# Pauses counted in whole scans, chains placed block by block, and the last layer norm, FFN and store by pairs of tiles

### What does this kernel compute?

```python
x = x + 0.5 * ffn(layernorm(x))        # per group g: (h @ W1[g].T + b1[g]) @ W2[g].T + b2[g]
x = x + ssm(layernorm(x))
x = x + 0.5 * ffn(layernorm(x))

def ssm(x):                            # 512 channels, 16 states each
    x_in, z = split(x @ Wi.T + bi)
    u = silu(causal_conv4(x_in) + conv_b)
    dt = softplus(x_in[..., :32] @ Wdt.T + bdt)
    A = -exp(A_log)
    h = h * exp(dt * A) + dt * Bm * u  # one step in time, for each channel and state
    y = sum_n(h * Cm)
    return (y * silu(z)) @ Wo.T + bo + x * Dv.mean()
```

### Which lines change?

- Pauses (`REST`, `SHIFT`, `WAIT`) are counted in time of whole scans: in the two blocks that are split, where a scan is half as long, they take twice as many steps. `WAIT`, the pause ahead of the part of a normalising step that VectorE does, is 6 in place of 4.
- `PLAN`, `DTS` and `PROJ` hold a place for every block or part of tokens in place of one for all; `dts(1)` and `proj(1)` have places of their own. `RATE` is 240 in place of 200, and `SENDS` gives the replication of dt*u other scans.
- A skip step (four tiles on GpSimd) is given out tile by tile.
- The last layer norm (23), the FFNs behind it and the last store go by pairs of tiles, joined with the last output projections in one list written out by hand. The transposed tiles of norm 23 go to XT in place of XF.

```diff
-RATE, STORE = 200, 100
+RATE, STORE = 240, 100
...
-PLAN = {"outs": (0, 2), "back0": (0, 11), "back1": (1, 1), "x0": (0, 0), "first0": (0, 10), "front0": (0, 1),
-        "x1": (0, 0), "first1": (0, 1), "front1": (0, 10), "ln0": (1, 1), "ln1": (2, 1), "merge0": (2, 6),
-        "merge1": (0, 14), "outs3": (1, 4), "skips": (3, 11)}
-DTS, PROJ = -21, -25
-
-SENDS, LATE = {9: (0, 1), 12: (2,), 14: (3,)}, {14: (0, 1, 2), 15: (3,)}
+PLAN = {"outs": ((2, 8), (7, 6), (12, 5)), "back0": ((2, 13), (7, 2), (11, 7)),
+        "back1": ((3, 10), (10, 3), (13, 10)), "x0": ((0, 10), (4, 1), (7, 15)),
+        "first0": ((0, 10),), "front0": ((0, 6), (3, 14), (7, 1)),
+        "x1": ((0, 0), (2, 10), (6, 10)), "first1": ((0, 0),),
+        "front1": ((0, 1), (4, 13), (8, 13)), "ln0": ((1, 8), (4, 10), (9, 15)),
+        "ln1": ((0, 15), (6, 1), (9, 8)), "merge0": ((2, 4), (7, 1)),
+        "merge1": ((0, 8), (3, 0)), "outs3": ((13, 8),),
+        "dts1": ((0, 11),), "proj1": ((0, 8),),
+        "skips": ((3, 9), (6, 0), (10, 5))}
+
+DTS, PROJ = (-21, -22, -21, -21), (-23, -25, -27, -25)
+
+SENDS, LATE = {8: (0,), 9: (1,), 15: (2, 3)}, {14: (0, 1, 2), 15: (3,)}
 HREST = 2, 0, 3
 WARM = 3
 REST = 4
 SHIFT = 2
-WAIT = 4
+WAIT = 6
...
     left = [0, 0]
+    pace = [2]
...
+    def rest_for(slots):
+
+        left = 2 * slots
+        while left > 0:
+            yield 0
+            left -= pace[0]
...
-        for _ in range(REST if g >= 2 else 0):
-            yield 0
+        yield from rest_for(REST if g >= 2 else 0)
...
-        for _ in range(0 if early(c) else WAIT):
-            yield 0
+        yield from rest_for(0 if early(c) else WAIT)
         if c == 22:
             yield from after(("scan", len(UNITS) - 1))
         do("vnorm", c)
...
     def skips(it):
         yield from after(("xtc", 6 * it + 2, 1), ("xtc", 6 * it + 3, 1))
         for hf in range(2):
-            do("skip", 6 * it + 2 + hf)
-            yield 0
+            for i in range(4):
+                do("skip", 6 * it + 2 + hf, i)
+                yield 0
...
     def begin(k, s):
 
-        it, r = divmod(k, 4)
         for first, chain in ((DTS, dts), (PROJ, proj)):
-            ko = (16 * k + s - first) // 16
-            if 1 < ko < 16 and (s - first) % 16 == 0:
-                yield chain(ko)
-            if (k, s) == (0, 8):
-                yield chain(1)
-        if it:
-            if PLAN["outs"] == (r, s):
+            for ko in range(2, 16):
+                if 16 * k + s == 16 * ko + first[ko % 4]:
+                    yield chain(ko)
+        if (k, s) in PLAN["dts1"]:
+            yield dts(1)
+        if (k, s) in PLAN["proj1"]:
+            yield proj(1)
...
+        for it in range(NIT):
+            if (k, s) in PLAN["outs"][it - 1:it]:
...
             needs[outs(3, 1, 0, 2)] = 0
-            needs[back(3, 0)] = 0
+            needs[norm(22)] = 0
         if (k, p, s) == (15, 1, 7):
             until("sq", 22)
         for n in range(2):
             left[n] = min(max(left[n], -STORE) + RATE, STORE)
+        pace[0] = 1 if k in SPLIT else 2
         step(k < 2)
         slot = now
     until("vnorm", 22)
     do("red", len(UNITS) - 4)
     until("xtc", 22, 1)
     do("yz", 15, 1)
-    run(outs(3, 1, 2, 4))
-    a = back(3, 1)
-    next(a)
-    until("store", 6)
-    run(a)
+    step(True)
+    assert not needs
+
+    for pr in (2, 3):
+        do("opa", 3, 1, pr)
+        do("opm", 3, 1, pr)
+    for pr in range(2):
+        do("op", 3, 1, 2 + pr)
+        do("sq", 23, pr)
+    for pr in range(2):
+        for part in ("vvar", "rstd", "vsr", "voff", "vnorm"):
+            do(part, 23, pr)
+        do("fm", 3, 1, 0, pr)
+        do("ffn", 3, 1, 0, pr)
+        do("xt", 23, pr)
+        do("xtc", 23, pr)
+    do("store", 6)
+    for pr in range(2):
+        do("fm", 3, 1, 1, pr)
+        do("ffn", 3, 1, 1, pr)
+        do("store", 7, pr)
     do("end")
...
+                    g, *part = a
+                    pairs = part or (0, 1)
+                    for pr in pairs:
                         e.wait_ge("ffn", g // 2, 1, g % 2, pr)
-                    ov = out[512 * g:512 * g + 512, :].rearrange("(i p) d -> p i d", p=P)
-                    eng.dma_start(ov, X[:, g % NX, :, :]).then_inc(sems[DMA["store"](g)], 16)
+                    tiles = slice(2 * pairs[0], 2 * pairs[-1] + 2)
+                    ov = out[512 * g:512 * g + 512, :].rearrange("(i p) d -> p i d", p=P)[:, tiles, :]
+                    eng.dma_start(ov, X[:, g % NX, tiles, :]).then_inc(sems[DMA["store"](g)], 16)
...
+                    if c == 23:
+                        e.wait_ge("xim", 15, 1)
+                        e.wait_ge("zm", 15, 1)
+                        eng.activation(XT[:, :, 256 * j:256 * j + 256],
+                                       bank("xt", c, j).rearrange("p (j n) -> p j n", j=2), ACT.Copy).then_inc(sems["xtc"])
+                        return
```

More of the change, by code:

```diff
@@ L26 @@
     "wa": lambda n: f"wa{n % NW}",
-    "store": lambda g: f"store{g % 2}",
+    "store": lambda g, pr=0: f"store{g % 2}",
     "repd": lambda k, q, p: f"repd{q}" + "h" * p,
@@ L324, in dts @@
         do("dtl", k, 0)
-        for _ in range(REST):
-            yield 0
+        yield from rest_for(REST)
         do("dt", k, 0)
@@ L343, in proj @@
         do("sh", k)
-        for _ in range(SHIFT):
-            yield 0
+        yield from rest_for(SHIFT)
         yield from after(("repw", k - 1, 3, passes(k - 1) - 1))
@@ L438, in outs @@
                 yield from after(("yz", *gated(last, pr)))
-                yield from after(("skip", 6 * it + 2 + pr // 2))
+                yield from after(("skip", 6 * it + 2 + pr // 2, 2 * (pr % 2) + 1))
                 yield 1
@@ L450, in begin @@
     def begin(k, s):
-        it, r = divmod(k, 4)
         for first, chain in ((DTS, dts), (PROJ, proj)):
-            ko = (16 * k + s - first) // 16
-            if 1 < ko < 16 and (s - first) % 16 == 0:
-                yield chain(ko)
-            if (k, s) == (0, 8):
-                yield chain(1)
-        if it:
-            if PLAN["outs"] == (r, s):
-                yield outs(it - 1, 1)
[L462 to L465, removed]
@@ L466, in begin @@
-        if it + 1 < NIT:
+            for ko in range(2, 16):
[7 more added lines that the diff above has]
+            if (k, s) in PLAN["outs"][it - 1:it]:
+                yield outs(it - 1, 1)
             for hf in range(2):
-                if PLAN[f"x{hf}"] == (r, s):
+                if (k, s) in PLAN[f"back{hf}"][it - 1:it]:
+                    yield back(it - 1, hf)
+            for hf in range(2):
+                if (k, s) in PLAN[f"x{hf}"][it:it + 1]:
@@ L469, in begin @@
                     yield load(2 * it + 2 + hf)
-                if PLAN[f"front{hf}"] == (r, s):
+                if (k, s) in PLAN[f"front{hf}"][it:it + 1]:
                     yield front(it + 1, hf)
             for hf in range(2):
-                if PLAN[f"ln{hf}"] == (r, s):
+                if (k, s) in PLAN[f"ln{hf}"][it:it + 1]:
                     yield norm(6 * it + 8 + hf)
[L475 to L479, removed]
@@ L480, in begin @@
-        if PLAN["skips"] == (r, s):
-            if it + 1 < NIT:
+            for hf in range(2):
+                if (k, s) in PLAN[f"first{hf}"][it:it + 1]:
+                    yield merge(2 + hf)
+                if (k, s) in PLAN[f"merge{hf}"][it:it + 1]:
+                    yield merge(2 * it + 4 + hf)
+            if (k, s) in PLAN["skips"][it:it + 1]:
                 yield skips(it + 1)
-        if it == 3 and PLAN["outs3"] == (r, s):
-            yield outs(it, 0)
+        if (k, s) in PLAN["outs3"]:
+            yield outs(3, 0)
@@ L671, in weights, with tiles @@
             return heads[g][:, 513 * c:513 * c + 513] if g < 2 else W[:, n % NW, :]
+        def tiles(pr):
+            return slice(2 * pr[0], 2 * pr[0] + 2) if pr else slice(0, 4)
         def tokens(c):
@@ L742, in do @@
                 elif stage == "store":
-                    g, = a
-                    for pr in range(2):
+                    g, *part = a
+                    pairs = part or (0, 1)
+                    for pr in pairs:
                         e.wait_ge("ffn", g // 2, 1, g % 2, pr)
-                    ov = out[512 * g:512 * g + 512, :].rearrange("(i p) d -> p i d", p=P)
-                    eng.dma_start(ov, X[:, g % NX, :, :]).then_inc(sems[DMA["store"](g)], 16)
+                    tiles = slice(2 * pairs[0], 2 * pairs[-1] + 2)
+                    ov = out[512 * g:512 * g + 512, :].rearrange("(i p) d -> p i d", p=P)[:, tiles, :]
+                    eng.dma_start(ov, X[:, g % NX, tiles, :]).then_inc(sems[DMA["store"](g)], 16)
                 elif stage == "repd":
@@ L768, in do @@
                 elif stage == "end":
-                    for g in (6, 7):
-                        e.wait_ge("store", g)
+                    e.wait_ge("store", 6)
+                    e.wait_ge("store", 7, 1)
             schedule(do)
@@ L792, in do @@
```

(57 more changed lines are left out.)

### What does the profiler show before the change?

How to read it: one execution, slowest core, us unless ns; L and a number is a source line. 1 busy time by engine, 2 the same in 40 slices (tenths; PEclk the granted TensorE clock), 3 DMA queues, 4 the chain that set the end, 5 groups by cost and what they waited for, 6 DMA issues and landing times.

```text
span 785.1 us, 8285 instructions
## 1 busy us (share of the span) xinstructions
PE 649.6 (83%) x2912; PEld 332.7 (42%) x2912; DVE 672.4 (86%) x460; ACT 601.6 (77%) x1066; POOL 278.4 (35%) x188
## 2 busy tenths in 40 slices
PE   7868776979986999989897999985857998855967
PEld 5632332633441565635242574531212744312626
DVE  2438837699999998999999999999999999999680
ACT  2488858689887889969877989888778788683453
POOL 0107020134274555724447553809900045000030
PEclk8997888989996999999997999997888999886979
DMA  8341345370738060262727050533233422523001
GB/s 299 128 161 64 111 133 189 100 248 19 292 118 297 29 240 3 82 213 91 258 103 246 33 209 1 188 107 142 99 151 91 164 78 101 194 90 125 1 1 53
DMA packets 40010, 103.08 MB, mean 131 GB/s; under 512 B 4064, under 2 KB 13024, under 8 KB 39968
## 3 DMA queue, kind: packets, MB, share of 16 engines
q1 hardware_dynamic: 37408, 94.40, 33.0%
q10 hardware_dynamic: 2560, 8.14, 4.7%
HBM read 23.08 MB, written 4.19 MB: 35 GB/s over the span
## 4 chain that ended last, share of the span: by engine, by line
PE 31%; issue 25%; ACT 20%; POOL 12%; DMA 6%; DVE 4%; ACTq 1%; POOLq 0%; SPq 0%; DVEq 0%
ACT G L1052 8%; PE Y L1328 6%; PE MB L1295 5%; DMA XI<-XI 5%; PE MB L1352 4%; POOL MS L838 4%; DVE G L1172 3%; PE MB L1273 3%; PE MB L1213 3%; PE MB L1254 3%; ACT XN L879 2%; POOL X L831 2%; POOL XN L817 2%; ACT XI L972 2%; ACT L954 2%
## 5 line engine op out<-in xcount | busy, mean ns | idle before, releaser
L1052 ACT ACTIVATE G<-RD,COL 128x1024 f32<-128x1024 f32 (+1 forms) x288 | 279.7, 1043 | 92.9 <-PE Y L1328 89.0
L1172 DVE TENSOR_TENSOR_SCAN G<-G,STT,RV 128x1024 f32<-128x1024 f32 (+1 forms) x160 | 313.5, 2018 | 10.2 <-ACT G L1052 9.7
L1172 DVE TENSOR_TENSOR_SCAN G<-G,RV 128x1024 f32<-128x1024 f32 (+1 forms) x128 | 270.0, 2164 | 10.7 <-ACT G L1052 5.4
L1328 PE MATMUL Y<-G,RW 128*32 128x512 f32 x1024 | 142.3, 673 | 55.2 <-DVE G L1172 51.2
L791 POOL TENSOR_SCALAR LV<-LV 128x4 f32<-128x4 f32 x19 | 21.2, 1116 | 339.7 <-ACT XN L879 339.4
L1295 PE MATMUL MB<-XI,DIAG 128*64 128x512 f32 x248 | 78.2, 769 | 31.5 <-DMA XI<-XI 31.5
L1328 PEld LDWEIGHTS Y<-G,RW 128*32 128x32 f32 x1024 | 27.8, 117 | 143.1 <-DVE G L1172 74.8
L800 POOL TENSOR_TENSOR LV<-LV,HALF 128x4 f32<-128x4 f32 x24 | 49.4, 2057 | 65.2 <-DVE LV L1127 63.6
L1254 PE MATMUL MB<-MT,XF 128*128 128x256 f32 x256 | 62.9, 390 | 9.2 <-ACT XF L899 7.1
L1273 PE MATMUL MB<-XT,WI 128*128 128x512 f32 x128 | 64.3, 634 | 1.0 <-ACT XT L899 1.0
L831 POOL TENSOR_SCALAR X<-X,LV 128x256 f32<-128x256 f32 x32 | 63.8, 2004 | 0.8
(11 more groups left out here) (88 smaller groups left out, 763.4 us busy)
## 6 DMA issues: line engine op xcount, KB each, us to landing
RD<-DW SPq DMA_DIRECT2D x60, 512.0 KB, 3.6
RV<-DW SPq DMA_DIRECT2D x60, 512.0 KB, 6.2
W<-in_w SPq DMA_DIRECT2D x48, 256.5 KB, 3.4
XI<-XI ACTq DMA_DIRECT2D x30, 256.5 KB, 5.7
X<-in_x SPq DMA_DIRECT2D x8, 512.0 KB, 6.4
out<-X SPq DMA_DIRECT2D x8, 512.0 KB, 3.0
G<-in_w SPq DMA_DIRECT2D x4, 513.0 KB, 8.1
RV<-in_w SPq DMA_DIRECT2D x4, 513.0 KB, 12.3
```

The lines of the kernel that those rows point to most:

```text
L1052: eng.activation(G[:, i % NG, t0:t1], RD[:, q, t0:t1], ACT.Exp, scale=NAC[:, states(i):states(i) + 1]).then_inc(sems["exp"])
L1172: eng.tensor_tensor_scan(g, g, RV[:, (4 * k + q) % NR, t0:t1], STT[:, idx:idx + 1] if goes_on else 0.0, ALU.mult, ALU.add).then_inc(sems[" ...
L1328: ins = eng.matmul(Y[32 * q:32 * q + 32, 512 * h:512 * h + 512], RW[:, states(i + o), :], G[:, (i + o) % NG, 512 * h:512 * h + 512], start ...
```

### What were the times without the change?

| | before |
|---|---|
| time, median of 3 runs (lowest, highest) | 786.7 us (785.24, 787.95) |
| profiled execution: time, span | 786.94 us, 785.1 us |
| VectorE (DVE) busy | 672.4 us, 86% |
| TensorE (PE) busy, weight loads beside it (PEld) | 649.6 us, 83%; 332.7 us |
| ScalarE (ACT) busy | 601.6 us, 77% |
| GpSimd (POOL) busy | 278.4 us, 35% |
| granted TensorE clock, mean | 0.904 |
| share of the chain that ended last | PE 31%, issue 25%, ACT 20%, POOL 12%, DMA 6%, DVE 4% |

### Did it help?

Run time went down by 2.4%.

The changed kernel takes 767.58 us (median of 4 runs, 766.12 to 769.9) against 787.18 us before: a ratio of 0.9762, 95% interval 0.9737 to 0.9788, or 19.6 us less. Its profiled execution has a span of 766.3 us against 785.1 us.

The account below looks back on a forecast made before the run. VectorE's successive scans were taken to bound the kernel from the second block of channels, its idle time being winnable: 786.7 - 14 - 2 + 3 - 1 = 772.7 us, called 774 us for what a moved chain spoils, between 764 and 788 us.

Parts of the forecast that it names:

- main step: Before the normalising operation, 80 to 740 us: the longer pause removes 14 of VectorE's 20.2 us wait for GpSimd.
- the account of the places: Newly placed chains, shifting ScalarE and TensorE work: 2 us won from 80 to 200 us, 3 us taken back later.
- new waits in later blocks: Later blocks, where ScalarE and TensorE are at 87% and 91%: 3 us taken back.
- The first two blocks: Stretch from 80 to 200 us, VectorE busy 91.66 of 120 us: 2 us from newly placed chains, beside the GpSimd wait.
- The tail: After the last scan: the last layer norm by pairs gives 1 us, the smaller last store included.
- The way in which it could have been slower: Longer first-block pauses push the next block's replication past its scans, repeated in several blocks: 792 us; slower had chance 0.14.

### Why was the prediction right in its range, and where it was wrong?

The prediction was 774 us, between 764 and 788, and the kernel took 767.6 us. Its main step was that the longer pause removes VectorE's wait for GpSimd ahead of the normalising operation. That held: the wait fell from 20.2 to 0.7 us over the window from 80 to about 740 us (14 us were expected). In the last fourteen blocks it fell from 11.4 to 0.7 us, which is nearly all of the fall of VectorE's idle time there, from 21.2 to 9.9 us.

**The main cause** of the 19.6 us is therefore the end of this wait, 10.7 of the 18.8 us by which the profiled span is shorter, but the pause alone doesn't win it. With the pause at 6 and the old places the wait is gone too (2.0 us) and the kernel takes 820.8 us, 34 us more than before; with the new places and the pause at 4 it takes 800.7 us. Pause and places had to change together. Part of what ties them is the phase, the number of the scan modulo four, in which the FFNs' matmuls are queued, since exponentials and reductions go on the queues every four scans. In phase 2 the copy of the transposes and the copy of the FFN's result both stand between two groups of exponentials, and ScalarE waits for the matmuls between them: 3.87 and 2.87 us in one place of the new kernel with the pause at 4, and VectorE then 5.21 us. In the same place of the changed kernel a group of exponentials stands between the two copies, and ScalarE doesn't wait. Over the last fourteen blocks ScalarE waits for FFN matmuls for 1.5 us in the kernel before and 2.3 us in the changed one, but for 17.9 us in the new kernel with the pause at 4, 16.3 us of it in phase 2, and for 14.1 us in the kernel before with the pause at 6, 12.2 us of it in phase 2. Holding the transposes ahead of the FFNs until the matmuls fall in phase 2, in the otherwise unchanged new kernel, cost 61 us (829.0 us), a part of which may come from the delay itself. Holding them for phase 0 in the kernel with the old places and the pause of 6 gave 21.5 us back (from 820.8 to 799.3 us), though the work came later by it.

**The step that failed** is the account of the places: "I count 2 us for this, and take back 3 us for new waits in later blocks." It treated the places as a small term beside the pause. Together the waits in later blocks didn't grow: those other than for GpSimd were 9.8 us before and 9.2 us after. With the old places, `RATE` and `SENDS` put back into the changed kernel it took 822.7 us, 55 us more than with the new ones: VectorE is idle for 60.0 us in the last fourteen blocks in place of 9.9 us, and the first two blocks take 129.7 us in place of 119.6 us. The places don't win by themselves; they keep the longer pause from costing over 30 us. The prediction's sum came near because it took for granted the thing that the places provide, which is luck for this step.

**The first two blocks**: the prediction put 2 us on them beside the end of the wait for GpSimd. From the first scan to the third block it took 121.75 us before and 119.63 us after, 2.1 us less; but this stretch scatters. The four profiles with the new early places have 119.6, 116.2, 115.5 and 114.3 us, the three with the old early places and single-step pauses 121.8, 123.8 and 123.4 us, so the mean gain is nearer 6.6 us (116.4 against 123.0 us; one execution each, of kernels that differ in pause and hold). In the pair of profiles compared here VectorE's idle time in these blocks hardly fell, from 36.0 to 35.6 us. Its two long waits for GpSimd there (6.63 and 2.20 us, which the prediction had inside its 14 us) are gone, and so are those for dt*u's replication (5.17 us) and one for the exponentials (4.73 us); but one of 10.71 us ahead of the next block's dt and one of 5.51 us for the exponentials, right ahead of the third block, are new. The first scan's start, 1.8 us earlier, is no gain that can be claimed: it came at 50.37 us in the kernel before and at 47.12 us in the same kernel with only the pause raised.

**The tail**: 1 us was expected from the pairs, 2.25 us were measured between the two kernels and 2.4 us with only the tail exchanged. Of the 2.25 us the last copy's earlier end gave 1.4 us and the shorter stretch behind it, with the smaller last store, 0.85 us.

**The way in which it could have been slower**, pauses that push the next block's replication past its scans (792 us), didn't come about with the new places. The risk was real and larger than priced, but came by another way, the queues of ScalarE and TensorE.

**Open**: the kernel with the old places, pause 6 and the transposes held for phase 0 has as many FFN steps in phases 0 and 1 as the changed one, and as the one before (20 each), and is still 32 us slower than the changed one, with 31 us of VectorE idle time that isn't for GpSimd. So the phase of the FFNs is not all that ties pause and places, and the rest of the 55 us isn't split up. TensorE waits 21.7 us there for the shifted copy of XI ahead of the convolution, against 4.3 us in the changed kernel, which fits the moved places of the projections; but it waits 17.4 us for it in the kernel before as well, which isn't slow for it, and this wasn't tried by itself. Nor were `RATE`, `SENDS`, the doubled pauses in the split blocks and the skips by tiles tried alone.

### What carries over to other kernels?

Where a periodic group of work (here exponentials and reductions every four scans) shares in-order queues with a chain that goes from engine to engine and back, place the chain's two visits to one queue on either side of a periodic group; check this placing again after every change of a pause, since a pause changed by half a period here cost over 30 us either way. A pause ahead of a GpSimd result is to be measured beside a busy VectorE, not beside an idle one. A parameter and the places tuned around it are to be judged together: each taken back alone says only that they fit each other.

### What did the hardware show that was not expected?

GpSimd's operations of 4 elements per partition took 0.20 us while VectorE was idle (at 144.64 us) and 2.22 us while it scanned (at 272.69 us), about the length of a scan (2.28 us). As the waits for GpSimd went, GpSimd's own busy time rose from 278.4 to 301.7 us for nearly the same instructions; the rise is in its own share of the normalising, 38 operations that took 58.5 us before and 83.9 us after. That it found VectorE standing still less often fits, and wasn't tried by itself. The Trainium skill, "SBUF — State Buffer", section "SBUF: two separate sides", says that the two engines share a port pair as an exclusive lock: a VectorE operation with two SBUF inputs, as this scan is, and a GpSimd operation that reads SBUF can't have it together, and the one that starts first keeps it for its whole instruction. By that rule a small operation waits out the scan under way; the scan that began at 272.57 us and the 2.22 us from 272.69 us agree.

The order of the work up to the tail being the same (the changed kernel, and the same with its old tail), the first scan began at 46.69 us in one execution and at 48.59 us in another, and the third block at 162.16 and 168.22 us. Differences of one profile that lie in the first two blocks are worth little without a second one.
